# Norm weights' row product widened to 128 rows and moved ahead of the first key products, with one more unit of unused products

**Trace summary.** The page is one execution under the profiler, slowest core; times in us unless marked ns, Lnnn a source line. Parts: engine busy times, 40 slices in busy tenths (PEclk is TensorE's granted clock), DMA queues, the critical chain, the costliest instruction groups (busy, mean ns, idle before and its releaser), DMA issues.

```text
span 88.0 us, 1639 instructions; the slowest of 8 cores (85.2 to 88.0 us)
## 1 busy us (share of the span) xinstructions
PE 81.8 (93%) x488; PEld 55.9 (64%) x488; DVE 63.7 (72%) x160; ACT 47.1 (53%) x189; POOL 40.9 (46%) x71
## 2 busy tenths in 40 slices
PE   5947999999999999999999999999999999999950
PEld 5933245446452437466597997886897776888830
DVE  0350027999999999999999999999892410587950
ACT  2330027675544999264715999899990574202300
POOL 3081006999896769975454074800456000006130
PEclk9996599999999999999999999999999999999999
DMA  1979899999989999510000000000000000000011
GB/s 28 131 236 220 222 335 416 313 354 220 230 309 383 349 296 303 138 40 0 0 7 0 0 0 0 0 7 0 4 0 0 0 0 0 7 4 0 0 59 60
DMA packets 4203, 10.28 MB, mean 117 GB/s; under 512 B 609, under 2 KB 1826, under 8 KB 3938
## 3 DMA queue, kind: packets, MB, share of 16 engines
q1 hardware_dynamic: 4048, 10.11, 39.1%
q10 hardware_dynamic: 146, 0.07, 0.4%
HBM read 9.52 MB, written 0.26 MB: 111 GB/s over the span
## 4 chain that ended last, share of the span: by engine, by line
PE 75%; DVE 12%; DMA 6%; issue 3%; SPq 1%; DVEq 0%
PE bank L531 16%; PE bank L395 11%; PE bank L495 8%; PE bank L520 8%; PE bank L416 6%; DMA Wk<-wk 6%; PE bank L503 5%; PE bank L479 5%; PE net L571 5%; PE net L588 5%; PE bank L405 2%; DVE bank L891 2%; DVE t L882 1%; DVE t L898 1%; DVE sq L924 1%
## 5 line engine op out<-in xcount | busy, mean ns | idle before, releaser
L654 ACT ACTIVATE junk<-bank 128x128 bf16<-128x128 f32 (+1 forms) x44 | 11.5, 277 | 10.7 <-PE bank L416 6.0
L395 PE MATMUL bank<-Wq,xT 128*128 128x512 f32 x32 | 15.2, 603 | 0.0
L531 PE MATMUL bank<-Wo,cT 128*128 128x256 f32 x64 | 14.9, 381 | 0.0
L531 PEld LDWEIGHTS bank<-Wo,cT 128*128 128x128 f32 x64 | 11.8, 190 | 1.9 <-issue 0.4
L776 POOL TENSOR_TENSOR prob<-prob,rinv 128x512 f32<-128x512 f32 x7 | 7.3, 1048 | 10.7 <-DVE rinv L1028 10.4
L674 ACT ACTIVATE prob<-bank,nb 128x128 f32<-128x128 f32 x32 | 11.3, 383 | 0.1
L765 POOL TENSOR_TENSOR t<-t,rq 128x512 f32<-128x512 f32 x8 | 8.3, 1038 | 4.8 <-DVE t L898 4.6
L654 ACT ACTIVATION_READ_ACCUMULATOR junk<-bank 128x1 f32 (+1 forms) x44 | 9.2, 209 | 0.0
L395 PEld LDWEIGHTS bank<-Wq,xT 128*128 128x128 f32 x32 | 5.6, 190 | 5.4 <-issue 5.4
L735 POOL TENSOR_TENSOR rq<-sse,neghalf 128x4 f32<-128x4 f32 x8 | 8.3, 1039 | 0.6
L495 PE MATMUL bank<-kTb,qT 128*128 128x128 f32 x64 | 8.4, 277 | 0.0
(11 more groups left out here) (121 smaller groups left out, 161.8 us busy)
## 6 DMA issues: line engine op xcount, KB each, us to landing
Wq<-wq SPq DMA_DIRECT2D x4, 512.0 KB, 12.7
Wo<-wo SPq DMA_DIRECT2D x4, 512.0 KB, 19.8
d_s<-d1w SPq DMA_DIRECT2D x1, 1024.0 KB, 11.5
d_s<-d2w SPq DMA_DIRECT2D x1, 1024.0 KB, 14.4
Wk<-wk SPq DMA_DIRECT2D x2, 256.0 KB, 5.4
Wv<-wv SPq DMA_DIRECT2D x1, 512.0 KB, 8.1
rows_s<-rows SPq DMA_DIRECT2D x1, 512.0 KB, 18.8
Vb<-Va SPq DMA_DIRECT2D x3, 128.0 KB, 12.4
```

The costliest lines, as they stand in the source:

```text
L395: last = nc.tensor.matmul(dst, xT[:, n, c, :], w[:, c, :], start=(c == 0), stop=(c == DC - 1))
L531: last = nc.tensor.matmul(projected(n), cT[:, slot(CT_SLOTS, s), 128 * h:128 * h + 128], Wo[:, G * j + h, :], start=(s == first_of(n) and ...
L654: last = nc.scalar.activation(junk[rows_, at % 2, 128 * h:128 * h + 128], bank_of(of, i)[rows_, 128 * h:128 * h + 128], ACT.Square, accum_ ...
```

**Timings so far.**

| | us |
|---|---|
| measured, three runs | 89.94, 92.43, 92.57 |
| median | 92.43 |
| profiled execution: span of the slowest core (core 4) | 88.0 |
| spans of cores 0 to 7 | 85.7, 86.0, 85.2, 87.3, 88.0, 86.0, 86.5, 86.7 |
| mean granted TensorE clock of cores 0 to 7 | 0.994, 1.000, 1.000, 0.996, 0.981, 1.000, 1.000, 1.000 |
| TensorE busy, core 4 | 81.8 (93%) |
| VectorE busy, core 4 | 63.7 (72%) |

**Reference program.**

```python
def _rms_norm(x, w):
    y = xf * jax.lax.rsqrt(jnp.mean(xf * xf, axis=-1, keepdims=True) + EPS)
    return (y * (1.0 + w.astype(jnp.float32))).astype(x.dtype)
...
    q = (xn @ Wq.T); k = (xn @ Wk.T); v = (xn @ Wv.T)      # per head
    q = _rms_norm(q, qn_w)
    k = _rms_norm(k, kn_w)
    q = q * cos + _rotate_half(q) * sin
    k = k * cos + _rotate_half(k) * sin
    ... # scores, mask, softmax, context
    return out @ Wo.T
...
    s = attention(layernorm(x))
    g = _silu(_L0_ffn_ref(layernorm(x), ...))
    x = x + s * g
```

**Change tried.** The unit `rep` moves ahead of `Ka:1`, and a unit `warm:5` of two unused 128x128 products follows it. The tile `wrows_in` gets 128 rows instead of one; VectorE sets all of it to zero first, ScalarE waits for that and then issues the load of the weights into row 0. The product then contracts over 128 rows, of which 127 are zero.

```diff
--- before.py
+++ after.py
@@ -47,7 +47,7 @@
 
 
 PE_ORDER = units("""
-    warm:0 warm:1 warm:2 warm:3 xT:1 warm:4 xT:2 Ka:1 Ka:2 rep:0 K:1 K:2 mean:0 Q:0 var:0 Q:4 V:2 Q:5 aggm:0 kT:2
+    warm:0 warm:1 warm:2 warm:3 xT:1 warm:4 xT:2 rep:0 warm:5 Ka:1 Ka:2 K:1 K:2 mean:0 Q:0 var:0 Q:4 V:2 Q:5 aggm:0 kT:2
     Q:1 mean:1 xT:0 V:1 var:1 T:4 K:0 d1:0 Q:7 Q:3 d2:0 T:1 G:1 d2T:0 Q:2 mean:2 kT:0 G:2 var:2 T:7 T:3 Q:6 kT:1 T:5
     d1:1 S:3 S:4 d2:1 T:2 S:5 d2T:1 S:2 mean:3 T:6 S:1 var:3 T:0 S:6 X:3 S:0 d1:2 X:4 C:3 X:2 C:4 X:5 S:7 d2:2 O:4
     d2T:2 C:5 mean:4 X:6 C:2 var:4 X:0 O:5 C:0 d1:3 X:7 X:1 O:0 C:7 d2:3 C:1 d2T:3 O:2 bc:0 O:1 C:6 O:3 O:6 O:7
@@ -210,7 +210,7 @@
 
         t1, t2 = sb("t1", [128, len(T_SLOTS), 512]), sb("t2", [128, len(T_SLOTS), 512])
         qT = sb("qT", [128, STEPS, 512])
-        wrows_in = sb("wrows_in", [1, 2 * DH])
+        wrows_in = sb("wrows_in", [128, 2 * DH])
         ss, sse, rq = (sb(n, [128, STEPS, G]) for n in ("ss", "sse", "rq"))
         nb, rsum, rinv = (sb(n, [128, STEPS, 4]) for n in ("nb", "rsum", "rinv"))
         pT = sb("pT", [128, len(PT_SLOTS), 512])
@@ -243,6 +243,7 @@
         l_vup = sem("l_vup")
         st_out = [sem(f"st_out{n}") for n in (1, 2)]
         p_init = sem("p_init")
+        v_zero = sem("v_zero")
         pe = {u: sem("pe_" + u) for u in dict(PE_ORDER)}
         ac = {u: sem("act_" + u) for u in dict(ACT_ORDER)}
         dv = {u: sem("dve_" + u) for u in dict(DVE_ORDER)}
@@ -440,7 +441,7 @@
                 eng.wait_ge(p_init, 1)
                 eng.wait_ge(l_wrows, 16)
                 bank_free(eng, "rep", 0)
-                nc.tensor.matmul(bank_of("rep", 0)[:, 0:2 * DH], ones[0:1, :], wrows_in[:, :], start=True,
+                nc.tensor.matmul(bank_of("rep", 0)[:, 0:2 * DH], ones[:, :], wrows_in[:, :], start=True,
                                  stop=True).then_inc(pe["rep"], 1)
 
             def warm(halves):
@@ -697,7 +698,8 @@
                 nc.scalar.activation(hT[:, :, :], zz[:, k].unsqueeze(2).to_broadcast([128, HC, STRIP]),
                                      ACT.Gelu).then_inc(ac["gelu"], 1)
 
-            eng.dma_start(wrows_in[:, :], wrows.rearrange("(o a) d -> o (a d)", o=1)).then_inc(l_wrows, 16)
+            eng.wait_ge(v_zero, 1)
+            eng.dma_start(wrows_in[0:1, :], wrows.rearrange("(o a) d -> o (a d)", o=1)).then_inc(l_wrows, 16)
             eng.dma_start(identf[:, :], ident).then_inc(l_ident, 16)
             for kind, i in ACT_ORDER:
                 if kind == "rows":
@@ -969,6 +971,8 @@
                 p3 = prob[:, slot(PROB_SLOTS, s)].rearrange("p (c n) -> p c n", c=4)
                 nc.vector.tensor_tensor(p3, p3, rinv[:, s, :].unsqueeze(2).to_broadcast([128, 4, 128]),
                                         ALU.mult).then_inc(dv["norm"], 1)
+
+            nc.vector.memset(wrows_in[:, :], 0.0).then_inc(v_zero, 1)
 
             for kind, i in DVE_ORDER:
                 if kind == "norm":
```

**Forecast.** TensorE was taken to bound the kernel; core 4 saves 1.7 + 0.6 = 2.3 us, but core 3 then ends last, so the execution gains 0.7 us, perhaps half lost to the late identity: 91.2 us, range 89.3 to 92.9.

**Outcome.** Slower: a run takes 1.8% more time than it did.

| | kernel before | changed kernel |
|---|---|---|
| executions, us | 89.52, 89.72, 89.94, 92.43, 92.57, 102.68 | 90.95, 91.79, 92.57, 103.54, 103.57, 104.06 |
| median of the six | 91.19 | 98.06 |
| ratio to before | | 1.018, 95% interval 1.010 to 1.027 |
| span of the slowest core, profiled execution | 88.0 | 89.1 |

The ratio compares two executions of the changed kernel (90.95 and 91.79 us) with three of the kernel before (89.52 to 89.94 us) and leaves the slower ones out, among them three of the changed kernel in which one or two pairs of neighbouring cores ran at a mean granted clock of 0.82 to 0.84 and took 100.8 to 102.2 us.

A forecast was written before the change was run, and what follows sets the result against it.

The forecast's parts named there:

- moving the product: TensorE, ahead of the keys: costs nothing before the chunk on cores with the wait, saves 0.62 us behind it; neutral elsewhere.
- the wait for Wk: TensorE idle before the first key products until Wk's first chunk lands: 1.10 us on core 4, 0.50 us on core 3.
- the zeroing's delay: VectorE's added memset delays the norm weights' load, and the identity's behind it on the same queue, by an estimated 0.4 us.
- The unused pair: Two added unused products on TensorE ahead of the keys, priced at 0.39 us; adds 0.2 to 0.4 us without the wait.
- the two moved pieces together fill 0.9 us: TensorE ahead of the first key chunk: norm weights' product and unused pair together fill about 0.9 us of the wait.
- the unused pair in the wait helps to keep the clock: TensorE before the keys: filling the wait with product and pair should keep the clock; core 4 saves 1.7 us thereby.
- 2.3 us earlier: Core 4, up to its last key product: saves 1.7 + 0.6 = 2.3 us.
- the slowest core counts: End of the execution: with core 4 mended, core 3 at 87.3 us ends last, so the gain is 0.7 us, not 2.3.
- product and pair fill the wait for Wk: TensorE before the first key chunk: both run inside the wait, costing nothing ahead of the chunk on cores with it.
- The rival named in the prediction: Identity delays turned x by 0.4 us, unused pair adds 0.4 us before keys, no clock spared: 93.0 us; no separate chance.

**Why the prediction was wrong.**

The prediction was 91.2 us, range 89.3 to 92.9, with 63% on no change over 2%; it expected a small gain over the 92.43 us known then (the median of all six executions of before is 91.19). Measured were a median of 98.06 us and, from executions in which no core fell to a granted clock of 0.81, a ratio of 1.018 (1.010 to 1.027).

**The main cause of the median: the norm weights' product was taken out from between the two key chunks.** The four 128x512 key products (eight records in the trace) then follow each other, and pairs of neighbouring cores drop to a granted clock of 0.81, in the profiled executions at about 11 to 12.5 us, and keep it to the end; such a core takes 97 to 104 us where the others take 85 to 91. (One pair took 93 us at a mean of 0.91; by that mean it fell later.) With the product moved alone, three of five executions took 100.7 to 104.7 us; with the product and the unused unit moved ahead, eleven of twelve took 101.2 to 105.4, on two chips. The changed kernel did so in three of six, 103.5 to 104.1 us. With something between the chunks, the one-row product, a 128-row product or two products of the ones tile with itself, no core did so in 39 executions of variants. Eleven of these had the norm weights' product ahead of the keys, as in the kernels that fell, and differed from the kernel with the product moved alone only by two unused products between the chunks (run on another chip). Of 52 executions of the kernel before one took over 95 us (102.68); the clocks of its cores are not on record, so the order makes the fall frequent and may not be the only thing that can bring it.

The step that failed is that moving the product costs nothing on cores with the wait for Wk and is neutral on those without it. It counted the product's 0.69 us, which is moved, and not what the product did by standing where it stood. No row of before shows that; it could be had only by running it. Which power or activity measure acts is not shown either: the traces give the clock and what ran before it fell, no more.

**The main cause of the 1.8%: the identity lands late.** The prediction took the zeroing's delay, 0.4 us, as the delay of the load behind it. The size of the issue's delay was right (0.43 us), the delay of the landing was mis-sized: on core 4 the identity landed 3.0 us later, as its load took 5.9 us instead of 3.3, and TensorE's wait for it grew from at most 0.61 us to 0.72 to 2.95 us. Zeroing and wait alone cost 3.6% (1.026 to 1.045), with TensorE waiting 1.66 to 3.42 us for the identity in the profiled execution. With the whole change but the identity loaded first, the slowest core outside the fallen pairs took 87.0 to 87.8 us, against 89.1 to 90.7 with the identity late. Before, the identity was issued at 1.29 us, ahead of Wk's first chunk on SyncE's queue (1.64 us); now it was issued at 1.72 us, behind it, and on core 4 the engines' DMA share was 0.92 to 1.14 from 4 to 8 us, where before it had been 0.14 from 4 to 5 us, when the identity landed. That the place behind Wk is what stretched the load is the likely reading; no run separates it from the delay itself. The Trainium skill, "DMA: Bandwidth & Descriptors", section "Issuing engines are not separate DMA queues", says that loads started by ScalarE and SyncE end up on the same 16 DMA engines and interleave there; the 5.9 us agree with that.

A second thing can cost as much, and the prediction did not have it. Where the product kept its single row and stood ahead of the keys, some cores ran it and the keys at about half speed: with only this move, one core needed 6.14 us for the four key products instead of 3.60 and its execution took 90.84 us, without any late load. In the 28 executions with such an order 31 of 224 core spans were 88.5 us or more at a mean recorded clock above 0.985, against 5 of 368 for the kernel before beside them. Outside the fallen pairs that is 31 of 176. With the 128-row product and the identity in time there was none among the 34 spans outside fallen pairs, so in the changed kernel the late identity remains the cause that the runs support; why the one-row product has this effect is open.

**A misread term.** The unused pair was priced from the row of 0.39 us, taken as two products; it is one product, recorded twice. The two products of the pair held up what follows by 0.44 us at full clock (core 0 of the changed kernel, 6.62 to 7.06 us) and by 0.86 us at half (core 4, 9.13 to 9.99). That the two moved pieces together fill 0.9 us came true at full clock (core 0, 6.18 to 7.06) by luck, since the 128-row product is shorter than the one-row product it was priced by.

**What was right.** That the unused pair in the wait helps to keep the clock and is nearly free: added alone it gave 0.994 (0.9885 to 0.9996), and one of 80 core spans had a mean recorded clock of 0.985 or below, against 7 of 104 for the kernel before on the same chip; this is support, not proof. In the changed kernel this was lost, because the longer wait for the identity came ahead of it: core 4 idled 2.95 us, its clock fell at 8 us to 0.77 and 0.50, and its last key product ended 1.16 us later than before, where 2.3 us earlier had been forecast. That the slowest core counts also held. That product and pair fill the wait for Wk did not: on core 4 Wk had landed when the keys could start, so both stood ahead of the keys.

**The rival named in the prediction** (late identity by 0.4 us, pair ahead of the keys, no clock spared, 93.0 us) had the parts of the smaller loss, with the landing delay too small: executions whose cores keep away from 0.81 took 90.95 to 92.57 us. It had nothing of the larger one.

**What stays open.** What makes one pair fall and its neighbours not: with the whole change and the identity first, all eight cores began the key products between 6.57 and 8.00 us of the profiled execution, and only cores 4 and 5 fell. In the three profiled executions with fallen pairs, all twelve fallen cores had run the four key products in 3.60 to 3.67 us, that is at full clock, and two cores that needed 5.9 and 6.2 us for them did not fall; but nine others at full clock did not fall either. One more, with a wait of 0.46 us between its chunks, kept its clock too. And how far a gap must part the chunks.

**What to carry to other kernels.**

A wait put ahead of a load delays all loads behind it on that queue, and it can be by more than the wait: here 0.43 us at the issue became up to 3.0 us at the landing, most likely since another queue's loads had got ahead. Put the load that must wait behind the one that the critical engine needs first. Going further gave nothing here: in the kernel before, loading the identity first only moved the wait to Wk (90.18 to 93.06 us against 89.30 to 91.80). And a small product between two dense blocks of products on all cores may be doing something by its place: before moving it, look at the granted clock of every core in several executions, not at one profile.

**What the hardware showed that was not expected.**

- A third level of the granted clock, 0.81, beside 1.00 (2.4 GHz) and 0.50 (1.2 GHz). In the profiled executions it came to both cores of a pair (0 and 1, 2 and 3, 4 and 5, 6 and 7) within about a microsecond, between 11 and 13 us, and stayed to the end; records of 128x256 products took 437 ns instead of 379. The Trainium skill, "TensorE: Matmul & The Clock Gate", section "Seeing it yourself", describes a peak-current limiter that takes a whole die to 13/16 of the clock once three of its cores run dense matmuls. The level agrees (13/16 is 0.8125). The traces differ in the rest, and they decide here: a fall took pairs, not always dies (in one execution cores 2 to 7 fell and 0 and 1 did not), and all eight cores ran dense products in kernels that never fell.
- The recorded clock can stand at 1.00 while products take longer. In the changed kernel core 1 took 0.64 us for one unused product for which core 0 took 0.39, and 4.21 us for the four key products against 3.60, both at a recorded 1.00; with the zeroing and wait alone the slowest core took 3.73 and 3.66 us for its two key chunks at 1.00, instead of 1.96 and 1.98. Durations of equal products are the safer reading, and a count of cores by their recorded clock misses such cores.
- A product over 128 rows, 127 of them zero, was quicker than the same product over one row: at full clock the next product started 0.44 us after it instead of 0.62 to 0.63. Why is not shown.
